# Projections of the stages in two sweeps over the halves of the array

## What was changed

A projection of a stage is computed as products of 64 rows instead of 128. Its result is cut into two halves of 256 columns, in two adjacent banks. In the first sweep half 0 is accumulated over the upper 64 rows and half 1 over the lower 64 rows, in turns; in the second sweep each half takes the other rows. Between the sweeps stands the step's second pair of score tiles for the maxima, and the second sweep waits for the end of the first (`first_sweep`). A piece that shares the ring takes two turns instead of one, transposes too. Projections of the prologue, of the tail and of the last stage's late steps stay as they were. In the diff `...` marks what is left out.

```diff
+PROJECTIONS = ("qk", "v", "wo", "gate", "pre")
...
-            if i in at and at[i] not in self.late:
-                ring.append(at[i])
+            if self.shares_ring(i):
+                ring += [self.at[i], self.at[i]]
...
+    def by_halves(self, name, k):
+        return not self.by_turns and name in PROJECTIONS and (name, k) not in self.late
...
-        scoresT = [pb(f"scoresT{i}", [P, HALF]) for i in range(TURNS)]
+        scoresT_pair = [pb(f"scoresT{i}", [P, 2, HALF]) for i in range(TURNS // 2)]
+        scoresT = [scoresT_pair[i // 2][:, i % 2, :] for i in range(TURNS)]
...
+            if ph.by_halves(name, k):
+                return scoresT_pair[ph.turn((name, k))[0] // 2][:, :, 0:D]
...
+            def project_by_halves(dst, moving, swap):
+                for n, (weights, features) in enumerate(moving):
+                    for t in range(2):
+                        g = slice(TILE * (t ^ swap), TILE * (t ^ swap) + TILE)
+                        one = mm(dst[:, t, :], weights(t)[g], features(t)[g], start=(swap, n) == (0, 0),
+                                 stop=(swap, n) == (1, len(moving) - 1))
+                return one
+
+            def feature_products(et, operands):
+                rows_of = slice(et * P, (et + 1) * P)
+                for hi, lo, u in operands:
+                    for dt in range(DT):
+                        for w, f in ((w_hi, hi), (w_hi, lo), (w_lo, hi)):
+                            yield (lambda t, w=w, u=u, dt=dt: w[:, u, dt, rows_of],
+                                   lambda t, f=f, dt=dt: f[:, dt, t * D:(t + 1) * D])
+
+            def token_products(u, k):
+                for dt in range(DT):
+                    for f, w in ((f_hi, w_hi), (f_hi, w_lo), (f_lo, w_hi)):
+                        yield (lambda t, f=f, dt=dt: f[:, dt, (2 * k + t) * P:(2 * k + t + 1) * P],
+                               lambda t, w=w, dt=dt: w[:, u, dt, :])
+
+            def project(ph, name, k, swap):
+                dst = bank(ph, name, k)
+                if swap == 0:
+                    take_turn(ph, (name, k))
...
+                if swap == 1:
+                    pe.wait_ge(first_sweep, sweeps[ph.b, name, k])
+                project_by_halves(dst, list(products), swap).then_inc(full if swap else first_sweep, 1)
...
                     if not ph.in_a_row(i):
                         for n in (2, 3):
                             exponents(ph, i, n)
+                    halves = ph.shares_ring(i) and ph.by_halves(*ph.at[i])
+                    if halves:
+                        project(ph, *ph.at[i], swap=0)
                     if maxima_run(ph, i):
                         for n in (2, 3):
                             max_scores(ph, i, n)
-                    if i in ph.at:
+                    if halves:
+                        project(ph, *ph.at[i], swap=1)
+                    elif i in ph.at:
                         fill(ph, *ph.at[i])
```

More of the change, by code:

```diff
@@ L114, in __init__ @@
         self.places = [self.place(n) for n in range(len(self.plan))] if self.by_turns else []
-        late = [(name, k) for i, name, k in self.plan if i is not None and not maxima_run(self, i)]
-        self.late = late
+        self.late = [(name, k) for i, name, k in self.plan if i is not None and not maxima_run(self, i)]
+        self.at = {step: (name, k) for step, name, k in self.plan}
         self.ring = self.turn_of_banks()
         self.features = [(name, k) for _, name, k in self.plan if name in FEATURES]
-        self.at = {step: (name, k) for step, name, k in self.plan}
     def of_steps(self):
@@ L153, in turn_of_banks @@
             return []
-        at = {i: (name, k) for i, name, k in self.plan}
         ring = []
@@ L157, in turn_of_banks, with shares_ring, second_turn @@
             ring += [4 * i + n for n in range(4)]
-            if i in at and at[i] not in self.late:
-                ring.append(at[i])
+            if self.shares_ring(i):
+                ring += [self.at[i], self.at[i]]
         assert all(isinstance(user, int) for user in ring[-TURNS:])
         return ring
+    def shares_ring(self, i):
+        return i in self.at and self.at[i] not in self.late
+    def by_halves(self, name, k):
+        return not self.by_turns and name in PROJECTIONS and (name, k) not in self.late
     def in_a_row(self, i):
-        return i - 1 not in self.at or self.at[i - 1] in self.late
+        return not self.shares_ring(i - 1)
     def turn(self, user):
         n = self.ring.index(user)
+        return (n - len(self.ring)) % TURNS, self.ring[n - TURNS] if n >= TURNS else None
+    def second_turn(self, user):
+        n = self.ring.index(user) + 1
         return (n - len(self.ring)) % TURNS, self.ring[n - TURNS] if n >= TURNS else None
@@ L347, in adaln_layer @@
         pv_done = sem("pv_done")
+        first_sweep = sem("first_sweep")
         acc_used = sem("acc_used")
@@ L396, in adaln_layer @@
         before, first, mid, last, after = phases()
+        halved = [(ph.b, name, k) for ph in (first, *map(mid, range(1, BATCH - 1)), last)
+                  for _, name, k in ph.plan if ph.by_halves(name, k)]
+        sweeps = {projection: n + 1 for n, projection in enumerate(halved)}
         def q_of(slot, h):
@@ L416, in bank, with two_halves @@
                 return scores[ph.late.index((name, k)) % BANKS]
+            if ph.by_halves(name, k):
+                return scoresT_pair[ph.turn((name, k))[0] // 2][:, :, 0:D]
             return scoresT[ph.turn((name, k))[0]]
+        def two_halves(ap):
+            return ap if len(ap.shape) == 3 else by_token(ap)
         def qk_before(ph, name):
@@ L451, in take_turn @@
                 place, prior = ph.turn(user)
+                if not isinstance(user, int):
+                    place, prior = ph.second_turn(user)
                 if prior is None:
@@ L457, in take_turn @@
                     wait_read(ph, *prior)
-                return scoresT[place]
+                return scoresT[ph.turn(user)[0]]
             def exponents(ph, i, n):
@@ new lines, in token_products @@
+            def token_products(u, k):
[7 more added lines that the diff above has]
+                    take_turn(ph, (name, k))
+                if name == "qk":
+                    th = k % 2
+                    if swap == 0:
+                        pe.wait_ge(split_features, ph.split("hT", 2 * th + 1))
+                    half = slice(th * HALF, (th + 1) * HALF)
+                    products = feature_products(k // 4, [(f_hi[:, :, half], f_lo[:, :, half], WQ + k // 2 % 2)])
+                elif name == "gate":
+                    th, et, gate = k // 6, k // 3 % 2, k % 3
+                    half = slice(th * HALF, (th + 1) * HALF)
+                    operands = [(f_hi[:, :, half], f_lo[:, :, half], WF + gate)]
+                    if swap == 0:
+                        pe.wait_ge(split_features, ph.split("h2T", 2 * th + 1))
+                    if ph.b > 1:
+                        operands.append((cell_hi, cell_lo, UF + gate))
+                        if swap == 0:
+                            pe.wait_ge(cell_split, 2 * (ph.b - 2) + th + 1)
+                    products = feature_products(et, operands)
+                else:
+                    source, u = {"v": ("hT", WV), "wo": ("oT", WO), "pre": ("h2T", WX)}[name]
+                    if swap == 0:
+                        pe.wait_ge(split_features, ph.split(source, 2 * (k // 2) + 1))
+                    products = token_products(u, k)
+                if swap == 1:
+                    pe.wait_ge(first_sweep, sweeps[ph.b, name, k])
+                project_by_halves(dst, list(products), swap).then_inc(full if swap else first_sweep, 1)
@@ L633, in steps @@
                 for i in range(STEPS):
+                    has_values = prior or i >= LAG
                     for n in range(4 if ph.in_a_row(i) else 2):
@@ L638, in steps @@
                             max_scores(ph, i, n)
-                    if prior or i >= LAG:
+                    if has_values:
                         weigh_values(ph, i)
@@ L746, in evacuate @@
                         act.wait_ge(split_features, ph.split("hT", n + 2))
-                    run(whole[:, n % 2, :], src, ACT.Identity,
+                    run(by_token(whole[:, n % 2, :]), two_halves(src), ACT.Identity,
                         bias=cols[:, BQ + which, et:et + 1],
@@ L765, in evacuate @@
                         bias = first_bias[:, gate, et:et + 1]
-                    run(gates[:, k % GATE_RING, :], src, ACT.Tanh, bias=bias,
+                    run(by_token(gates[:, k % GATE_RING, :]), two_halves(src), ACT.Tanh, bias=bias,
                         scale=1.0 if gate == 2 else 0.5).then_inc(act_read, 1)
@@ L945, in evacuate @@
                     one = v.tensor_tensor(v_heads(v_next, 2 * k, 2)[:, :, :, 0:DK],
-                                          src.rearrange("p (c h d) -> p c h d", c=2, d=DK), bias, ALU.add)
```

(5 more changed lines are left out.)

## What the kernel has to compute

```python
h = _layernorm(x) * (1 + ca) + sa
Q, K, V = proj(Wq, bq), proj(Wk, bk), proj(Wv, bv)
probs = softmax(einsum('bhqd,bhkd->bhqk', Q, K) / sqrt(dk))
out = einsum('bhqk,bhkd->bhqd', probs * col_scale, V)      # first key counts half
x = x + ga * (einsum('bld,ed->ble', out, Wo) + bo)
h = _layernorm(x) * (1 + cb) + sb
def step(c, xt):
    ft = sigmoid(xt @ wf.T + c @ uf.T + bf)
    it = sigmoid(xt @ wi.T + c @ ui.T + bi)
    gt = tanh(xt @ wc.T + c @ uc.T + bc)
    return ft * c + it * gt
...
y = tanh(einsum('tbi,oi->tbo', h, wo) + c_final @ uo.T + bo)
x = x + gb * y
```

## Where the time went without the edit

| | before |
|---|---|
| median of 3 runs | 1053.41 us |
| the profiled execution's own time | 1052.47 us |
| its span | 1050.6 us |
| TensorE (PE) busy | 998.5 us, 95% |
| weight loads (PEld) busy | 502.1 us, 48% |
| VectorE (DVE) busy | 826.7 us, 79% |
| ScalarE (ACT) busy | 653.7 us, 62% |
| share of PE in the chain that ended last | 84% |
| share of DVE in it | 11% |

### Its profile

One profiled execution on the slowest core, in us unless ns is written; L12 is line 12 of the kernel. 1 busy time (PEld: TensorE's weight loads), 2 busy tenths in 40 slices (PEclk: granted clock), 3 DMA queues, 4 the chain that ended last, 5 costly groups with the idle time before them and its releaser, 6 DMA issues.

```text
span 1050.6 us, 16566 instructions
## 1 busy us (share of the span) xinstructions
PE 998.5 (95%) x5840; PEld 502.1 (48%) x5840; DVE 826.7 (79%) x1524; ACT 653.7 (62%) x1231; POOL 296.6 (28%) x414
## 2 busy tenths in 40 slices
PE   5899999999999999999999999999999999999893
PEld 4654444433344444454354454555444345554782
DVE  6488977899899888887998887676788996631578
ACT  3106777677777767767767767555676776566142
POOL 4123443345153433000543413020441112102600
PEclk9967999999999999999998999999999999999997
DMA  6933124122512331121512421021312110001504
GB/s 248 181 100 76 40 79 124 37 76 46 121 33 71 92 117 31 44 77 36 117 32 72 136 87 54 9 74 36 78 32 72 32 32 2 12 32 63 228 1 160
DMA packets 58146, 78.56 MB, mean 75 GB/s; under 512 B 20816, under 2 KB 39120, under 8 KB 57040
## 3 DMA queue, kind: packets, MB, share of 16 engines
q1 hardware_dynamic: 57872, 77.11, 25.7%
q10 hardware_dynamic: 192, 0.39, 0.3%
HBM read 44.97 MB, written 27.26 MB: 69 GB/s over the span
## 4 chain that ended last, share of the span: by engine, by line
PE 84%; DVE 11%; DMA 2%; issue 1%; ACT 1%; ACTq 0%; SPq 0%; DVEq 0%
PE acc L488 23%; PE scoresT L469 18%; PE scores L446 15%; DVE max_half L824 7%; PE scoresT L503 5%; PE scoresT L505 4%; PE scoresT L504 4%; PE scoresT L513 2%; PE scoresT L522 2%; PE scoresT L515 2%; PE scoresT L514 2%; PE scoresT L549 2%; PE scores L503 1%; PE scores L505 1%; PE scores L504 1%
## 5 line engine op out<-in xcount | busy, mean ns | idle before, releaser
L824 DVE TENSOR_REDUCE max_half<-scores 128x1 f32<-128x512 f32 x1024 | 645.1, 682 | 135.5 <-PE scores L446 134.6
L705 ACT ACTIVATE probs<-scoresT 128x512 f32<-128x512 f32 x1024 | 546.5, 600 | 192.6 <-PE scoresT L469 191.2
L446 PE MATMUL scores<-stack 48*128 48x512 f32 x1024 | 282.0, 439 | 15.4 <-DVE max_half L824 11.5
L488 PE MATMUL acc<-probs,v_now 128*32 128x512 f32 x2048 | 274.9, 609 | 0.0
L469 PE MATMUL scoresT<-stack 51*128 51x512 f32 x1024 | 261.0, 480 | 2.0 <-ACT probs L705 1.4
L469 PEld LDWEIGHTS scoresT<-stack 51*128 51x128 f32 x1024 | 106.5, 186 | 219.4 <-ACT probs L705 182.0
L446 PEld LDWEIGHTS scores<-stack 48*128 48x128 f32 x1024 | 138.7, 190 | 118.2 <-DVE max_half L824 106.4
L488 PEld LDWEIGHTS acc<-probs,v_now 128*32 128x32 f32 x2048 | 40.7, 108 | 78.7 <-issue 48.0
L1287 POOL TENSOR_SCALAR max_parts<-neg_max 128x16 bf16<-128x16 f32 x31 | 6.3, 203 | 241.5 <-DVE neg_max L833 223.8
L503 PE MATMUL scoresT<-f_hi,w_hi 128*128 128x512 f32 x134 | 59.6, 445 | 4.7 <-DVE f_lo L892 4.7
L1173 POOL TENSOR_SCALAR f_hi<-whole 128x512 fp32r<-128x512 f32 x36 | 22.8, 633 | 138.9 <-ACT whole L738 116.9
(11 more groups left out here) (220 smaller groups left out, 968.5 us busy)
## 6 DMA issues: line engine op xcount, KB each, us to landing
stack<-halves SPq DMA_DIRECT2D x378, 64.0 KB, 2.9
halves<-parts SPq DMA_DIRECT2D x32, 512.0 KB, 2.8
x<-in_x SPq DMA_DIRECT2D x4, 1024.0 KB, 8.0
xn<-in_x SPq DMA_DIRECT2D x3, 1024.0 KB, 6.0
x_spill<-x SPq DMA_DIRECT2D x3, 1024.0 KB, 4.3
pre_spill<-attn SPq DMA_DIRECT2D x12, 256.0 KB, 2.0
stack<-pre_spill SPq DMA_DIRECT2D x3, 1024.0 KB, 6.9
probs<-x_spill SPq DMA_DIRECT2D x12, 256.0 KB, 9.6
```

What stands on the lines that cost most here:

```text
L446: mm(scores[m % BANKS][:, :], q_of(slot, h)[0:STACK, kt * P:(kt + 1) * P], k_of(slot, h)[0:STACK, kh * HALF:(kh + 1) * HALF], start=True, ...
L488: one = mm(acc[j:j + 32, :], v_now[:, kt, head * VW:head * VW + 32], probs[:, step % (LAG + 1), h, qh * HALF:(qh + 1) * HALF], start=(kt = ...
L705: run(probs[:, step % (LAG + 1), h, qh * HALF:(qh + 1) * HALF], scoresT[ph.turn(m)[0]], ACT.Exp).then_inc(exp_done, 1)
L824: v.tensor_reduce(max_half[:, hp % 2, col:col + 1], scores[m % BANKS][:, :], AX.X, ALU.max).then_inc(scores_used, 1)
```

## On the chip

The kernel now needs 0.7% more time.

| | before | after |
|---|---|---|
| median of 20 runs | 1053.76 us | 1062.55 us |
| lowest to highest | 1049.14 to 1061.6 us | 1056.68 to 1071.01 us |
| span of the profiled execution | 1050.6 us | 1061.0 us |

The ratio after to before is 1.007, 95% interval 1.0048 to 1.0091: slower by 0.7%, about 9 us. The forecast was 21 us faster; the time lies above the range that was given, and on the other side.

A forecast was written before the change was run, and what follows sets the result against it. The prediction took TensorE to set the pace in the stages (busy 236.53 of 240 us). From 1053 us it took 21 us, 26 us saved by 89 projections less 5 us taken back by VectorE: 1032 us, range 1014 to 1056.

The forecast's parts named there:

- 5 us of it taken back by VectorE: In the stages, VectorE has 14% of slack and still reduces every score tile, so it takes back 5 us.
- how long a projection keeps the array from the score tiles: On TensorE in the stages, this time per projection is what counts: 1.79 us before, 1.50 us after.
- what a projection saves: Per stage projection, twelve half-height pairs without tiling changes save 0.29 us; times 89 projections, 26 us.
- the wait between the sweeps: In each halved projection, the second sweep's wait for the first adds about 0.12 us, an estimate.
- all projections alike: Across the stages, the 0.29 us saved on one projection is taken alike for the others, with the same columns.
- The rival that was named: In projections, half-height products go one by one: 0.97 us more each, about 1140 us; slower by over 1% had 0.16.

## Afterwards

### Why the prediction was wrong

**The main cause.** The forecast was 1032 us, 21 us less than before: 26 us saved by the projections, 5 us of it taken back by VectorE. The change made the kernel 0.7% slower instead (1062.55 against 1053.76 us, interval 0.48% to 0.91%) because every piece that shares the ring of four banks now takes two turns of it, also the 96 short pieces that need one: transposes of the features (oT, hT, h2T) and the small transposes of norm and maxT. In the steps with these short pieces the next step's score tiles wait for an exponential that ends one tile later, the second of them for that of the step's last tile. A step is measured here from one start of `weigh_values` to the next. Between the two traces the steps with short pieces became 34.2 us longer, more than the 26.5 us by which those with projections became shorter. Of the 34.2 us, 29.7 us lie between the start of the short piece and the second score tile behind it, where the ring holds them up; 6.8 us lie ahead of norm and maxT, where score tiles wait for VectorE's maxima; the rest, 2.3 us, are small gains elsewhere. With the ring changed alone, and the projections whole as before, the kernel took 1076.36 us; with the projections in halves and only they on two turns it took 1040.34 us, 1.4% faster than the kernel before beside it (1054.4 us).

**The step that failed: the sum had no term for the banks.** The forecast said that what counts is how long a projection keeps the array from the score tiles, and priced the projections alone. The second turn was in the diff, and it was taken as free. That held, but for about 0.1 us in some steps, for the projections, which last long enough for ScalarE to catch up: with the ring changed alone the steps that carry one didn't become longer. It did not hold for short pieces: behind a transpose of h2T the second score tile of the next step started 0.48 us after the first instead of together with it, and the step grew from 2.94 to 3.38 us. Giving the transposes alone their single turn back brought the kernel to 1048.97 us and their steps from 126.3 to 113.7 us, while all other steps stayed. The Trainium skill, "TensorEngine Tiling (Array Packing)", Restrictions and Gotchas, has the warning that "Row tiling increases PSUM pressure", since row tiles write to different banks; the trace agrees, and adds that the pressure was paid by pieces that are not tiled at all.

**Right: what a projection saves.** The forecast put a projection of twelve pairs of half-height products at 1.50 us against 1.79 us, from the end of the score tiles ahead of it to the start of those behind it, without those between the sweeps, with 0.115 us a pair and 0.12 us for the wait between the sweeps. Measured on a `wo` projection (the rows that the forecast took for a value projection are one of `wo` too, with the same shapes): 1.51 us, 0.118 us a pair, and one weight load of 0.11 us exposed at the head of the second sweep, where the trace shows the load starting only at 322.64, after 0.15 us of waiting for the first sweep. Over 89 projections it forecast 26 us, and the steps gave 26.5 us. Some of that agreement is luck. With the ring changed alone the same steps were 6.0 us shorter, because a projection behind a short piece no longer waited, so against that kernel the sweeps shortened them by 20.4 us (377.1 to 356.7); with the short pieces back on one turn, where this doesn't enter, they were 24.9 us shorter than before. And the forecast took all projections for twelve pairs; 18 of the gates have twenty-four. The Trainium skill, the same page, Tiling Modes, states under Key Properties that changing the tiling mode drains TensorE, and that different tiles can load and multiply in parallel; the trace agrees with both (before, the first load came about 0.11 us after the score tiles had streamed, and after there is no such gap; a pair of loads takes one load's 0.19 us).

**Right only in the sum: all projections alike.** Those that VectorE reads (v, wo, pre) saved 12.3 us in 35 steps, 0.35 us each; those that ScalarE reads (qk, gate) 14.2 us in 54, 0.26 us each. In a qk step the projection's first weight load waited 0.18 us for an exponential, because ScalarE had just read out the projection before:

```profile
161.59 0.19 PEld L550 LDWEIGHTS scoresT<-f_hi,w_hi 64*128 64x128 f32 x2 [0.18 <-ACT probs L791]
```

**Right in size, but not the brake that mattered: VectorE.** The forecast let VectorE take back 5 us, because it was busy 86% of the time. In the steps with norm and maxT the time ahead of the piece, where score tiles wait for VectorE's maxima, became 6.8 us longer with the change, and stayed 7.3 us longer than before when the short pieces had one turn again. The 5 us were a guess, so that it came near is luck.

**The rival that was named did not come.** The strongest way to a slower kernel was said to be half-height products that go one by one, at about 1140 us. They went in pairs. The kernel became slower by a road that the forecast did not name.

**What is left: the clock.** Medians and sums of steps differ by some microseconds: with only the projections on two turns the kernel was 14 us faster than before by the medians (1054.4 to 1040.34), but 20.5 us by the steps of the traces. The granted clock of TensorE accounts for most of this. It has two levels in these traces, 2.4 and 1.2 GHz (1.00 and 0.50 in the profile). Before the first step, in code that is the same, the mean granted clock was 0.85, 0.84, 0.83, 0.83 and 0.80 in the five profiled executions, and the stretch took 85.7, 85.9, 88.7, 88.9 and 90.7 us. In its stages the kernel before ran at 0.50 from 553.9 to 560.7 us, where the kernel with only the projections on two turns kept 1.00; the two steps with transposes there make 2.3 of the 20.5 us. And the stretch before the first step was 2.8 us longer in the trace of that kernel than in the one of before. A straight line through time and mean granted clock of 51 executions, with one slope for all five kernels, misses none of them by more than 2.1 us. From it come these estimates for a mean clock of 0.970: before 1055.4 us, after 1061.8 us, the ring alone 1080.2 us, transposes back on one turn 1049.0 us, only the projections on two turns 1038.6 us. At equal clock, then, the change cost about 6 us, the ring alone about 25 us, and the sweeps brought about 18 us on the ring of two turns and 17 us where the short pieces take one. Why one execution is granted a lower clock than another stays open.

### What to carry to other kernels

When a change takes a second buffer of a shared ring, price it for every user of the ring, above all for the shortest: list whose buffer each one now inherits, and ask whether the engine that empties it is done by then. A gain on the busiest engine is only half the sum; the steps that the diff doesn't seem to touch are the other half. Sums of step lengths, split by what the step carries, find such a loss at once where busy shares (95% in both kernels) show nothing.

### What the runs showed of the hardware

Two products of 64 rows and 256 columns, each with a weight load of its own, kept up with one product of 128 rows: 0.118 us for a pair against 0.115 us, and in the gates this held over two sweeps of twelve pairs each. Two to four times as many products per projection (5840 to 7556 in all) cost no more than these 0.003 us a pair. A change between half-height and whole-height products cost about 0.1 us until the first weight load (from about 320.89 to 321.00 us in front of one `wo` projection), and 0.11 us of that load, at each end. The changed kernel's executions took 1056.68 to 1071.01 us, and the mean granted clock of TensorE went with the time: 0.975 in the shortest, 0.957 in the longest.
